# Causal zeros in the transposed scores: from a TensorE mask product per bank to a GpSimd select on the stored probabilities

### What is the reference?

```python
q = (x @ Wq.T).reshape(B, T, NH, hd).transpose(0, 2, 1, 3)      # k, v alike; B, T, NH, hd = 4, 512, 16, 16
att = jnp.einsum('bhtd,bhsd->bhts', q, k) / jnp.sqrt(hd)
mask = jnp.triu(jnp.full((T, T), neg), k=1)                     # neg: lowest float32
w = jax.nn.softmax(att + mask, axis=-1)
z = jnp.einsum('bhts,bhsd->bhtd', w, v)                         # then z @ Wo.T, gated residual
...
topk_vals, topk_idx = jax.lax.top_k(softmax(h @ gate_w), 2)     # E, F = 8, 512
gate, up = silu(einsum('td,edf->etf', h, w1)), einsum('td,edf->etf', h, w3)
y = einsum('te,etd->td', combine, einsum('etf,efd->etd', gate * up, w2))
```

### What was edited?

The product of `causal` and the identity at the end of each of the 176 score fills is gone; the last product of the scores closes the fill. After the last exponential of a key tile's four heads, GpSimd selects zeros into the first 128 columns of each head of `probs[k]` (128 partitions x 4 x 128 float32, in place), 64 times in all. `value_sum` waits for that select instead of the exponential. The products that mask the maxima (`mx`) stay.

```diff
+        probs_masked = sem("probs_masked")
@@ gpsimd
+                elif kind == "score" and key[2] in LAST_SLOT:
+                    _, g, n = key
+                    k = LAST_SLOT.index(n)
+                    diag = probs[k][:, :, 0:P]
+                    pool.wait_ge(exp_done, SLOTS * g + n + 1)
+                    pool.affine_select(out=diag, in_=diag, compare_op=ALU.is_ge, fill=0.0, base=0,
+                                       pattern=[[0, HG], [1, P]], channel_multiplier=-1).then_inc(probs_masked, 1)
@@ tensor, score
-                        pe.matmul(st[s % ST][:, a * w:(a + 1) * w], ks[0:KB, h, k * P:(k + 1) * P],
-                                  qs[0:KB, h, k * P:T], start=(a == 0), stop=False, skip_group_check=True)
-
-                    diag = st[s % ST][:, 0:nh * w].rearrange("p (h t) -> p h t", h=nh)[:, :, 0:P]
-                    pe.matmul(diag, causal[:, :], identb[:, :].unsqueeze(1).to_broadcast([P, nh, P]),
-                              start=False, stop=True, skip_group_check=True).then_inc(st_filled, 1)
+                        ins = pe.matmul(st[s % ST][:, a * w:(a + 1) * w], ks[0:KB, h, k * P:(k + 1) * P],
+                                        qs[0:KB, h, k * P:T], start=(a == 0), stop=(a == nh - 1), skip_group_check=True)
+                    ins.then_inc(st_filled, 1)
@@ tensor, value_sum
-                    pe.wait_ge(exp_done, SLOTS * g + LAST_SLOT[k] + 1)
+                    pe.wait_ge(probs_masked, TT * g + k + 1)
```

### Where does the old version spend its time?

One profiled execution on the slowest core, in us unless ns is written; L12 is line 12 of the kernel. 1 busy time (PEld: TensorE's weight loads), 2 busy tenths in 40 slices (PEclk: granted clock), 3 DMA queues, 4 the chain that ended last, 5 costly groups with the idle time before them and its releaser, 6 DMA issues.

```text
span 532.6 us, 10080 instructions
## 1 busy us (share of the span) xinstructions
PE 485.5 (91%) x3534; PEld 355.5 (67%) x3534; DVE 279.2 (52%) x697; ACT 255.1 (48%) x415; POOL 217.7 (41%) x238
## 2 busy tenths in 40 slices
PE   6978999999998989899787999599999999999991
PEld 3432544565554655455436999599999999999980
DVE  4587568767888577778344438822323223232220
ACT  3320457764684556745762374144544445444420
POOL 6620102213520564164362753755354453255522
PEclk8985899999999999999997999799999999999996
DMA  8566156415250535259684143554444345454321
GB/s 280 176 180 195 35 147 180 146 60 121 73 149 5 160 100 149 76 170 376 198 292 99 22 94 88 149 91 74 76 71 75 76 69 121 140 90 88 62 32 20
DMA packets 40513, 63.98 MB, mean 120 GB/s; under 512 B 4612, under 2 KB 31436, under 8 KB 38896
## 3 DMA queue, kind: packets, MB, share of 16 engines
q1 hardware_dynamic: 31440, 48.87, 30.6%
q0 software_dynamic: 9024, 14.47, 15.5%
HBM read 44.05 MB, written 21.38 MB: 123 GB/s over the span
## 4 chain that ended last, share of the span: by engine, by line
PE 71%; DVE 13%; issue 5%; DMA 4%; POOL 2%; ACT 2%; SPq 1%; POOLq 0%; DVEq 0%; ACTq 0%
PE mx L920 26%; PE st L930 11%; PE mx L993 6%; PE pv L1037 5%; PE misc L972 4%; DVE row_max L1313 4%; PE st L1020 4%; PE misc L1059 2%; PE mx L997 2%; PE st L912 2%; PE misc L964 2%; PE st L1024 1%; PE misc L1071 1%; POOL routed_dram L757 1%; DMA arena<-wk 1%
## 5 line engine op out<-in xcount | busy, mean ns | idle before, releaser
L920 PE MATMUL mx<-arena 128*128 128x128 f32 x1248 | 155.6, 279 | 6.3 <-DVE arena L1223 6.3
L920 PEld LDWEIGHTS mx<-arena 128*128 128x128 f32 x1248 | 151.4, 195 | 8.8 <-DVE arena L1223 7.1
L1313 DVE TENSOR_REDUCE row_max<-mx 128x1 f32<-128x512 f32 (+3 forms) x176 | 108.0, 636 | 28.9 <-PE mx L997 27.5
L827 ACT ACTIVATE arena<-st 128x512 f32<-128x512 f32 (+1 forms) x176 | 92.7, 555 | 46.4 <-PE st L1024 44.0
L860 ACT ACTIVATE arena<-arena 128x2048 f32 x37 | 70.7, 1912 | 53.0 <-PE mx L920 53.0
L1229 DVE TENSOR_TENSOR arena<-arena,mx 128x512 f32<-128x512 f32 x39 | 26.8, 687 | 113.2 <-PE mx L920 113.2
L930 PE MATMUL st<-arena 128*128 x312 | 74.1, 380 | 1.6 <-DVE arena L1245 0.9
L993 PE MATMUL mx<-arena 96*128 96x128 bf16 (+3 forms) x256 | 68.5, 323 | 5.8 <-DVE row_max L1313 4.8
L694 POOL DMA_INDIRECT sum_dram<-arena x25 | 39.7, 1589 | 62.4 <-DVE arena L1245 58.6
L1020 PE MATMUL st<-arena 99*128 99x512 bf16 (+3 forms) x256 | 62.2, 302 | 0.5 <-ACT arena L827 0.3
L930 PEld LDWEIGHTS st<-arena 128*128 128x128 f32 x312 | 56.3, 190 | 8.1 <-issue 2.0
(11 more groups left out here) (191 smaller groups left out, 549.9 us busy)
## 6 DMA issues: line engine op xcount, KB each, us to landing
arena<-w SPq DMA_DIRECT2D x24, 512.0 KB, 8.0
split_dram<-arena SPq DMA_DIRECT2D x16, 384.0 KB, 2.6
arena<-split_dram SPq DMA_DIRECT2D x16, 384.0 KB, 5.1
arena<-routed_dram SPq DMA_DIRECT2D x39, 129.5 KB, 2.1
arena<-split_dram SPq DMA_DIRECT2D x16, 256.0 KB, 5.3
arena<-split_dram SPq DMA_DIRECT2D x16, 128.0 KB, 5.6
arena<-x SPq DMA_DIRECT2D x3, 512.0 KB, 8.6
arena<-wmod SPq DMA_DIRECT2D x3, 512.0 KB, 6.7
```

What stands on the lines that cost most here:

```text
L827: act.activation(probs[k][:, h0:h0 + nh, :], src, ACT.Exp).then_inc(exp_done, 1)
L920: ins = pe.matmul(bank[:, i * P:(i + 1) * P], up_w[k % 2][:, which, j, i * P:(i + 1) * P], xg_cols[:, j, :], start=(i == 0 and j == 0), st ...
L1313: dve.tensor_reduce(row_max[:, u % 2, i, h0:h0 + nh], mx[f % 2][:, 0:nh * w].rearrange("p (h s) -> p h s", h=nh), AX_X, ALU.max).then_inc( ...
```

### What were the times without the change?

| | |
|---|---|
| median of 3 runs | 534.85 us (532.57 to 537.26) |
| profiled execution, its own time | 534.33 us |
| its span, granted TensorE clock | 532.6 us, 0.951 |
| busy: PE, DVE, ACT, POOL | 485.5, 279.2, 255.1, 217.7 us |
| PE, DVE, ACT, POOL busy in the 40 us from 135 us | 38.3, 33.3, 26.4, 11.4 us |
| the same in the 30 us from 175 us | 28.6, 21.7, 17.1, 19.6 us |

### What was predicted before the run?

It took TensorE as mostly setting the attention stage's pace, with VectorE's row maxima close behind. From 534.85 us it took 9 off for mask products and added 4.5 for selects: 530.4 us, 8 in 10 within 520 and 541.

### What happened to the run time?

Change in run time: +2.8%.

The changed kernel takes 548.10 us (median; 546.18 to 550.65) against 535.88 us before: a ratio of 1.0277, 95% interval 1.0235 to 1.0319. It is slower, where 530.4 us was forecast, and above the forecast range of 520 to 541 us. The ratios in this document are estimated from the fast runs of both kernels, so they can differ a little from the quotient of two medians (1.023 here).

A forecast was written before the change was run, and what follows sets the result against it.

The forecast's parts named there:

- TensorE set the pace in the attention stage: Attention stage, about 60 to 275 us: TensorE is the fullest engine and mostly sets the pace, VectorE's row maxima close behind.
- A mask product of 128 columns holds TensorE for 0.06 us: Score fills on TensorE: each 128-column product costs 0.06 us, the rest is pipeline tail; 15 us in all, the gain's upper bound.
- 9 of these 15 us come off the path: Attention stage: removing the mask products saves 9 us, as elsewhere TensorE waits on VectorE's reductions; chain of waits gave 5 us.
- The selects take 50 to 72 us of GpSimd: GpSimd, attention stage: 64 added selects, at most 1.13 us each, 50 to 72 us more busy time.
- GpSimd is under half full in most attention slices, at 0.7 in two: GpSimd, attention stage: the engine taking the selects is under half full in most slices, though at 0.7 in two.
- The selects cost 4.5 us, as most of their time is hidden: Attention stage: 4.5 us taken back in all; most select time hidden, since value products stand microseconds behind the last exponential.
- The last scatters before the expert stage come 3 to 4 us later, by the selects among them: GpSimd's list before the expert stage: three or four selects among the last scatters delay them by 3 to 4 us.
- The expert stage keeps its time: Expert stage, after attention: its duration stays unchanged.
- The way to the slower side: GpSimd held in list order, many selects late, TensorE idles 0.3 us each (19 us) against 9 saved: 545 us; slower by over 1%: 0.20.

The follow-up runs named there:

- free selects on a spare buffer: Against the changed kernel: mask products kept, selects write a spare buffer and don't wait for exponentials, value products don't wait for selects; 545.20 us against 535.02, ratio 1.0223.

### Why was the prediction wrong?

The main cause: the 64 selects, 0.64 us each, stand in GpSimd's list among scatters of 1.0 us and second-norm steps, and these come late. VectorE waits for the norm steps, TensorE for VectorE, and the expert stage for the scatters. With the mask products kept and the selects added the kernel took 548.74 us, 2.8% more than before, which is all of the changed kernel's 2.77%; with the selects left out as well as the products it took 532.39 us, 0.3% less than before. That the selects cost it is shown by these runs; that it goes mainly through the list is read from the traces, as selects also hold some instructions of VectorE that run beside them.

- **The prediction had TensorE set the pace in the attention stage, where the change acts: only half so.** It was busy 96% of the time from 60 to 240 us, but the end of a product in the profile isn't where the next may start. The Trainium skill (Perfetto Trace Analysis, section "Summary: the profiler window per engine type") says that TensorE's reported end is an estimate; the trace agrees, as the product after a mask product starts 0.06 us after it while its own duration is 0.22.
- **A mask product of 128 columns holds TensorE for 0.06 us: right.** Without it the next product starts 0.06 us sooner. For all 176 the prediction worked out 15 us.
- **9 of these 15 us come off the path: wrong.** With neither mask products nor selects the kernel gained 1.8 us (interval 0 to 3.7). In the 92 us between the first and the eighth group's value sums, 7/16 of the 15 us, 6.6 us, should have been at stake; the kernels without products there took 89.9 to 90.9 us instead of 91.8. Much of the time went into waits of the weight loads, over 90 us of it, for the exponential that frees a PSUM bank (3.3 us before, 6.4 without masks) and for the row maxima (8.1 and 9.0 us). The 1% of the span, 5 us, that the profile's chain of waits gave the mask product was also above what it was worth.
- **The selects take 50 to 72 us of GpSimd: too much.** They took 40.6 us, 0.64 us each where at most 1.13 was expected.
- **GpSimd is under half full in most attention slices, at 0.7 in two: half a misreading.** The two slices at 0.7 lie at 293 to 306 and 333 to 346 us, in the expert stage; in the attention stage none is above 0.6. The three at 0.6 behind 180 us (186 to 200, 226 to 240 and 266 to 280 us) are those in which scatters stand, and there the loss came.
- **The selects cost 4.5 us, as most of their time is hidden: the step that failed most.** They cost 15 us. The prediction looked at the average of GpSimd (under half full) and at whether value products wait for a select. These did stand 6.3 us for selects, but with the selects on a spare buffer, which no value product waits for, the time was still 2.6% above before. What counts is what stands behind a select in the list: norm steps (moments waited 3.6 us for GpSimd instead of 1.25, VectorE 3.95 us for the result, TensorE 3.38 us for VectorE) and scatters.
- **The last scatters before the expert stage come 3 to 4 us later, by the selects among them: right in place, wrong in size.** Four selects standing among the eight stretched them by 2.2 us, and one waiting ahead of the first by some 2; but the last started 12.9 us later, as 8.8 us had built up earlier. Where selects stood only in the first 14 of 16 groups the loss fell from 2.8% to 1.0%.
- **TensorE's clock wasn't in the sum.** Behind its 3.38 us wait the granted clock was 0.58 and 0.57 for 12 us, and around the end of the attention stage 0.50 to 0.52 for 20 us, where it had been 0.52 for 7; over the span it fell from 0.951 to 0.921. How the 15 us divide into standing and slow products wasn't tried apart.
- **The expert stage keeps its time: nearly.** 252.5 instead of 249.7 us in the profiled runs.
- **The way to the slower side**, many selects that come late and hold TensorE 0.3 us at each of the 64, gave 545 us, near the measured 548. Half of its mechanism was there, GpSimd held in list order; the price was not. TensorE stood at 6 selects only, 6.3 us instead of 19, and the 9 us it set against that were 1.8, so that the nearness of the two numbers is luck. Where GpSimd had no scatters (the first 8 groups), 32 selects in place of their products cost nothing (ratio 0.9987).

### What carries over to other kernels?

Price work that moves to a half-empty engine by its list, not by its average: ask in each stretch what stands behind the new instruction, and who waits for that. Before counting on a gain at the fullest engine, look at what its weight loads wait for; if three banks and a reduction already hold it now and then, a shorter product stream mostly turns into longer waits. Look also at what runs beside it on VectorE, as a select can hold it. And put the moved work only where the engine is idle: here half of the selects were free, and even they gained nothing sure.

### What did the runs show of the hardware?

A select over 128x512 float32 on GpSimd takes 639 ns, where one of 128x128 in the set-up took 283: 0.93 ns a column and 164 ns fixed, an estimate worked out from the two, so four times the columns cost 2.3 times the time. It slowed no reduction of VectorE that reads PSUM (635 against 636 ns), but it held other instructions of VectorE that ran beside it: a copy of 128x4 took 0.55 us instead of 0.17, and four norm instructions of 128x256 beside four selects in a row and a multiplication of GpSimd took 3.15 us instead of 1.38 (in the kernel with free selects on a spare buffer). And one wait of TensorE of 3.38 us was followed by 12 us at about the lower clock, in which it was otherwise busy 4.72 of 6 and 6.00 of 6 us.
